# Masking the decay sums in spare rows, and three smaller moves, in the first stage of a four-stage kernel

**Profiler page.** How to read it: one execution, slowest core, us unless ns; L and a number is a source line. 1 busy time by engine, 2 the same in 40 slices (tenths; PEclk the granted TensorE clock), 3 DMA queues, 4 the chain that set the end, 5 groups by cost and what they waited for, 6 DMA issues and landing times.

```text
span 248.8 us, 4330 instructions; the slowest of 8 cores (247.2 to 248.8 us)
## 1 busy us (share of the span) xinstructions
PE 229.1 (92%) x1532; PEld 188.7 (76%) x1532; DVE 169.2 (68%) x362; ACT 155.7 (63%) x307; POOL 134.6 (54%) x172
## 2 busy tenths in 40 slices
PE   7799999997899999999898999989999699999992
PEld 7788878886576576667586554668999599999991
DVE  3686389778678888877475332482548876775785
ACT  6556877535636887875257988846786176468430
POOL 5125573636508777767850545576655265785502
PEclk9999999999999999999999999999999979999998
DMA  6898200000000000007994000000006333360001
GB/s 140 256 335 281 79 1 3 0 3 0 0 3 0 1 0 0 1 3 207 314 326 169 0 0 3 1 3 0 1 3 253 120 137 111 142 256 0 3 1 42
DMA packets 3333, 19.88 MB, mean 80 GB/s; under 512 B 1008, under 2 KB 1264, under 8 KB 2032
## 3 DMA queue, kind: packets, MB, share of 16 engines
q1 hardware_dynamic: 3312, 19.61, 23.5%
HBM read 19.34 MB, written 0.26 MB: 79 GB/s over the span
## 4 chain that ended last, share of the span: by engine, by line
PE 57%; DVE 17%; ACT 13%; issue 5%; POOL 4%; DMA 3%; SPq 0%; POOLq 0%; ACTq 0%; DVEq 0%
PE ffn_bank L83 8%; PE ffn_bank L85 7%; PE ffn_bank L84 7%; PE attn_bank L83 5%; PE attn_bank L85 4%; PE attn_bank L84 4%; PE attn_bank L1212 3%; PE attn_bank L1194 3%; DMA attn_staged<-w 3%; ACT ffn_h_hi L1420 2%; ACT ffn_relu L1406 2%; PE attn_bank L96 2%; DVE ffn_pair L508 2%; ACT ffn_square L1410 1%; DVE ffn_relu L1497 1%
## 5 line engine op out<-in xcount | busy, mean ns | idle before, releaser
L85 PE MATMUL ffn_bank<-ffn_xT_hi,all_w_lo 128*128 128x256 f32 (+2 forms) x136 | 39.6, 291 | 0.0
L324 POOL TENSOR_TENSOR all_w_lo<-all_w,third_w_hi 128x512 fp32r<-128x512 f32 x16 | 22.5, 1438 | 14.7 <-ACT third_w_hi L320 14.7
L324 POOL TENSOR_TENSOR all_w_lo<-all_w,ffn_w_hi 128x512 fp32r<-128x512 f32 x16 | 22.1, 1410 | 13.2 <-ACT ffn_w_hi L320 13.2
L459 ACT ACTIVATE ffn_h_hi<-ffn_h 128x512 fp32r<-128x512 f32 x15 | 9.5, 632 | 27.2 <-DVE ffn_h L553 27.2
L85 PEld LDWEIGHTS ffn_bank<-ffn_xT_hi,all_w_lo 128*128 128x128 f32 (+1 forms) x136 | 26.1, 192 | 0.6
L1369 POOL TENSOR_TENSOR ffn_h_lo<-ffn_h,ffn_h_hi 128x512 fp32r<-128x512 f32 x14 | 18.1, 1295 | 6.6 <-ACT ffn_h_hi L1420 6.6
L83 PE MATMUL ffn_bank<-ffn_xT_hi,ffn_w_hi 128*128 128x256 f32 x64 | 18.9, 296 | 2.3 <-DVE ffn_h L553 2.3
L964 POOL TENSOR_TENSOR attn_at<-attn_at,attn_tri 128x256 f32<-128x256 f32 (+1 forms) x12 | 10.9, 916 | 17.4 <-ACT attn_at L1023 17.4
L84 PE MATMUL ffn_bank<-ffn_xT_lo,ffn_w_hi 128*128 128x256 f32 x64 | 18.7, 292 | 0.0
L556 DVE TENSOR_TENSOR ffn_h_lo<-ffn_h,ffn_h_hi 128x512 fp32r<-128x512 f32 x15 | 11.2, 745 | 10.5 <-ACT ffn_h_hi L459 10.5
L83 PE MATMUL ffn_bank<-ffn_xT_hi,third_w_hi 128*128 128x256 f32 x64 | 18.0, 281 | 0.0
(11 more groups left out here) (387 smaller groups left out, 763.6 us busy)
## 6 DMA issues: line engine op xcount, KB each, us to landing
all_w<-w SPq DMA_DIRECT2D x8, 1536.0 KB, 8.4
all_w<-w SPq DMA_DIRECT2D x1, 3216.0 KB, 19.4
attn_staged<-w SPq DMA_DIRECT2D x3, 512.0 KB, 8.6
all_w<-w SPq DMA_DIRECT2D x1, 1024.0 KB, 21.0
all_x<-x SPq DMA_DIRECT2D x2, 256.0 KB, 3.3
attn_staged<-w SPq DMA_DIRECT2D x1, 280.0 KB, 6.8
out<-all_x SPq DMA_DIRECT2D x2, 128.0 KB, 1.8
all_carry<-carry SPq DMA_DIRECT2D x1, 0.5 KB, 10.5
```

What stands on the lines that cost most here:

```text
L85: return pe.matmul(out, w_lo, x_hi, start=False, stop=stop, skip_group_check=True)
L324: return eng.tensor_tensor(self.lo[:, at, cols], self.staged[:, at, cols], self.hi[e % len(self.hi)][:, cols], ALU.subtract)
```

**Starting point.**

| what | value |
|---|---|
| median of 3 runs | 250.5 us (250.1 to 254.26) |
| the profiled execution | 250.52 us, span of its slowest core 248.8 us |
| TensorE busy (PE) | 229.1 us, 92% of the span |
| VectorE (DVE), ScalarE (ACT), GpSimd (POOL) busy | 169.2, 155.7, 134.6 us |
| chain that ended last, by engine | PE 57%, DVE 17%, ACT 13%, issue 5%, POOL 4%, DMA 3% |
| granted clock of TensorE, by core | 0.987 to 0.999 |

**Task.**

```python
def segsum(x):                       # x: (..., L) -> (..., L, L)
    ...
    s = jnp.cumsum(xx, axis=-2)      # entry [i,j] = sum x[j+1..i]
    return jnp.where(tri, s, -jnp.inf)

def ssd_chunked(x, A, B, C, chunk):
    L = jnp.exp(segsum(A))
    Y_diag = jnp.einsum('bclhn,bcshn,bhcls,bcshp->bclhp', C, B, L, x)
    ...
    Y_off = jnp.einsum('bclhn,bchpn,bhcl->bclhp', C, new_states, jnp.exp(A_cumsum))
    return (Y_diag + Y_off).reshape(b, s, h, p)

def mamba3_forward(u, in_proj_w, out_proj_w, D, dt_bias, A_log, ...):
    proj = jnp.einsum('bsd,ed->bse', layer_norm(u, ln_w, ln_b), in_proj_w)
    ...                              # z, x, B, C, dt are columns of proj
    y = ssd_chunked(x, dA, B, C, CHUNK)
    y = y + x * D[None, None, :, None]
    y = y * jax.nn.silu(z_flat)
    return u + jnp.einsum('bse,de->bsd', y, out_proj_w)
```

**Change tried.** The mask leaves TensorE's separate product. The sums (`cum`) and their negatives (`less`) fill only 32 of 128 partitions; the upper 64 partitions, which were zero, now hold rows of 0 and -2^100, and the selecting matrix (`sel`) holds in its upper 64 partitions a matrix of intervals, so the mask comes with the products that are made anyway. GpSimd builds the rows and the intervals, ScalarE spreads them to the 16 groups of `sel`. The high parts of the z weights are made by VectorE (early, before EL) in place of ScalarE (after G). D times x is added by transposes in place of plain products with the identity. The last part of the fold moves from before the chunk loop into its third chunk.

```diff
@@ RouteConst
     def build(self, pool):
...
+        pool.memset(self.above[:, :], 1.0).then_inc(self.s_zero, 1)
...
+    def build_intervals(self, pool):
+
+        half = self.above[P // 2:P, :]
+        pool.wait_ge(self.s_zero, 4)
+        pool.affine_select(out=half, in_=half, compare_op=ALU.is_ge, fill=0.0, base=-1,
+                           pattern=[[1, P]], channel_multiplier=-1).then_inc(self.s_zero, 1)
+        pool.wait_ge(self.s_zero, 5)
+        pool.affine_select(out=half, in_=half, compare_op=ALU.is_ge, fill=0.0, base=P // 2,
+                           pattern=[[-1, P]], channel_multiplier=1).then_inc(self.s_zero, 1)
+        pool.wait_ge(self.s_zero, 6)
+
     def spread(self, act):
         act.wait_ge(self.s_pick, 2)
-        act.activation(self.sel[:, :, :], self.pick[:, :].unsqueeze(2).broadcast_to([P, E2, P]), ACT.Copy)\
+        act.activation(self.sel[0:P // 2, :, :], self.pick[0:P // 2, :].unsqueeze(2).broadcast_to([P // 2, E2, P]), ACT.Copy)\
+           .then_inc(self.s_sel, 1)
+
+    def spread_intervals(self, act):
+        act.wait_ge(self.s_zero, 6)
+        act.activation(self.sel[P // 2:P, :, :], self.above[P // 2:P, :].unsqueeze(1).broadcast_to([P // 2, E2, P]), ACT.Copy)\
            .then_inc(self.s_sel, 1)
@@ order of the steps
             yield "RA", 0
+            yield "WL", 0
             yield "EL", 0
...
             yield "G", 0
-            yield "WL", 0
...
             yield "M", 3
-            yield "FOLD", 2
@@ GpSimd
             pool.memset(cum[:, :].bitcast(F32), 0.0).then_inc(const, 1)
-            pool.memset(never[:, :].bitcast(F32), 0.0).then_inc(zeroed, 1)
-            pool.wait_ge(zeroed, 3)
-            pool.affine_select(out=never[:, :], in_=never[:, :], compare_op=ALU.is_ge, fill=-1e30, base=0,
-                               pattern=[[1, P]], channel_multiplier=-1).then_inc(const, 1)
+            pool.memset(less[:, :].bitcast(F32), 0.0).then_inc(const, 1)
+            NEVER = -2.0 ** 100
+            for done, mask, base, to_l in ((6, cum, -1, 1), (7, less, P // 2, -1)):
+                pool.wait_ge(const, done)
+                rows_ = mask[P // 2:P, :].rearrange("p (t l) -> p t l", t=NT)
+                pool.affine_select(out=rows_, in_=rows_, compare_op=ALU.is_ge, fill=NEVER, base=base,
+                                   pattern=[[0, NT], [to_l, P]], channel_multiplier=-to_l).then_inc(const, 1)
+            pool.wait_ge(const, 8)
@@ ScalarE
-                    act.activation(less[:, :], cum[:, :], ACT.Copy, scale=-1.0).then_inc(sems["less"], 1)
+                    act.wait_ge(sems["const"], 6)
+                    act.activation(less[0:2 * E2, :], cum[0:2 * E2, :], ACT.Copy, scale=-1.0).then_inc(sems["less"], 1)
...
-                if what == "G":
-                    split_hi(range(FIRST, FIRST + 2))
@@ VectorE
                 if what == "WL":
+                    if t == 0:
+                        for n in range(FIRST, FIRST + 2):
+                            dve.wait_ge(w_landed[LANDS[n]], 16)
+                            dve.tensor_copy(w_hi[:, PIECES[n]], staged[:, PIECES[n]]).then_inc(sems["w_hi"], 1)
                     split_lo(range(FIRST + 2 * t, FIRST + 2 * t + 2))
...
                     dve.tensor_tensor(y2[:, :, :], y1[:, :, :] if t else yd, zs[:, :, tok], ALU.mult)\
                        .then_inc(sems["y2"], 1)
+                    if t == 2:
+                        folded.fold(dve, 2)
@@ TensorE
                 if what == "EL":
                     out = claim(pe, "el", t)
-                    pe.matmul(out[:, :], ident_r[:, :], never[:, :].unsqueeze(1).broadcast_to([P, HEADS, P]),
-                              start=True, stop=False, skip_group_check=True)
...
                     for i in range(HEADS):
                         pe.matmul(out[:, i * P:(i + 1) * P], sel[:, heads_.start + i, :], cum[:, tokens],
-                                  start=False, stop=False, skip_group_check=True)
+                                  start=i == 0, stop=False, skip_group_check=True)
@@
                     for f in range(KI):
                         pe.matmul(out[:, f * P:(f + 1) * P], skip(t)[:, f * P:(f + 1) * P], ident[:, :],
-                                  start=f == 0, stop=False, skip_group_check=True)
+                                  start=f == 0, stop=False, is_transpose=True, skip_group_check=True)
```

More of the change, by code:

```diff
@@ L277, in __init__ @@
         self.pick = c.sb("route_pick", [P, E2])
+        self.above = c.sb("mask_intervals", [P, P])
         self.sel = c.sb("route_sel", [P, E2, P], F32R)
@@ L1683, in mamba @@
         et = c.sb("et", [P, KI, TOK])
-        never, ident_r = c.sb("never", [P, P], F32R), c.sb("ident_r", [P, P], F32R)
         xdec = c.sb("xdec", [P, NT - 1, INNER])
@@ L1851, in _ @@
                                pattern=[[-1, P]], channel_multiplier=1).then_inc(const, 1)
+            pool.wait_ge(const, 4)
+            route_const.build_intervals(pool)
             for n in range(HALVES):
@@ L1923, in _ @@
             act.wait_ge(ident_ready, 3)
-            act.activation(ident_r[:, :], ident[:, :], ACT.Copy).then_inc(sems["sel"], 1)
             route_const.spread(act)
@@ L1927, in _ @@
                .then_inc(sems["sel"], 1)
+            route_const.spread_intervals(act)
             split_hi(range(1))
@@ L1970, in _ @@
                     act.wait_ge(sems["cum"], 1)
-                    act.activation(less[:, :], cum[:, :], ACT.Copy, scale=-1.0).then_inc(sems["less"], 1)
+                    act.wait_ge(sems["const"], 6)
+                    act.activation(less[0:2 * E2, :], cum[0:2 * E2, :], ACT.Copy, scale=-1.0).then_inc(sems["less"], 1)
                     take_bc(range(2, NT))
-                if what == "G":
-                    split_hi(range(FIRST, FIRST + 2))
                 if what == "M" and t == 0:
+                    act.wait_ge(sems["w_hi"], FIRST + 2)
                     split_hi(range(FIRST + 2, len(PIECES)))
@@ L2218, in _ @@
                     out = claim(pe, "el", t)
-                    pe.wait_ge(sems["sel"], 2)
-                    pe.wait_ge(sems["const"], 6)
-                    pe.matmul(out[:, :], ident_r[:, :], never[:, :].unsqueeze(1).broadcast_to([P, HEADS, P]),
-                              start=True, stop=False, skip_group_check=True)
-                    pe.wait_ge(route_const.s_sel, 1)
+                    pe.wait_ge(sems["sel"], 1)
+                    pe.wait_ge(sems["const"], 8)
+                    pe.wait_ge(route_const.s_sel, 2)
                     pe.wait_ge(sems["cum"], 1)
```

**Forecast.** The prediction took TensorE to set the pace around the change, with VectorE waiting 1.52 us for it in the chunk loop. Terms 1.8 + 0.5 - 0.3 = 2.0 us saved gave 248.4 us, range 247.4 to 249.9.

**After the run.** Change in run time: -0.51%.

| | before | after |
|---|---|---|
| median of 22 runs each | 250.26 us | 249.08 us |
| ratio, 95% interval | 1 | 0.9949 (0.993 to 0.9967) |
| span of the slowest core in the profile | 248.8 us | 247.2 us |
| spans of the eight cores | 247.2 to 248.8 us | 245.5 to 247.2 us |
| granted clock by core | 0.987 to 0.999 | 0.981 to 0.989 |

The change makes the kernel 0.5% faster, about 1.3 us of 250.26 by the ratio (the two medians lie 1.18 us apart). A few runs in which a die was disturbed are left out of the ratio.

The account below looks back on a forecast made before the run.

Parts of the forecast that it names:

- The mask: Before the chunk loop: eight mask products of 0.24 us leave TensorE's queue on the path, 1.9 us, counted as 1.8.
- The transposes: D times x in the chunk loop: four transposes save 0.46 us a chunk, about 0.5 us on the path.
- The fold in the third chunk: Third chunk on VectorE: 1.21 us and two small steps go where 1.52 us were idle, about 0.3 us lost.
- the three terms: The forecast's sum: 1.8 us from mask products, 0.5 from D times x, less 0.3 for the fold.
- The z weights: Two more copies on VectorE, idle 4.14 us before the z weights' low parts: cost nothing, and relieve ScalarE's queue.
- The rival: Masks on GpSimd overrun 3.56 us by 2 or more, delaying norms and scores: near 251.5 us; no separate chance given.

**Why the prediction was right in sign and where it missed.**

The prediction was 248.4 us, 2.0 us less than before, in a range of 247.4 to 249.9. Measured were 249.08 us, about 1.3 us less (ratio 0.9949, interval 0.993 to 0.9967). The main cause: the eight mask products that left TensorE are worth 1.78 us, and the transposes 1.41 us; the fold in the third chunk, moved first and alone, gives back 1.15 us; and then a fall of TensorE's clock before the last chunk, on five of eight cores, takes up to 1.24 us of what is left from the core on which it fell furthest.

Marks below are the end of the changed stage, counted from a core's first projection product, on an undisturbed core, that is one whose clock stayed at 1.00: 53.30 us before, 51.24 after.

- **The mask, forecast at 1.8 us: right.** Putting the mask products back into the changed kernel delayed the first chunk's result, and all after it, by 1.78 us, and made the kernel 250.65 us, slower than the one before (ratio 1.0035).
- **The transposes, forecast at 0.5 us: right for their own step, 1.41 us in the changed kernel.** Four transposes take TensorE 0.45 us less than the plain products in the first chunk. But putting the plain products back into the changed kernel cost 1.41 us. The 0.45 us decide who comes first, VectorE with the low part of the first chunk's result or GpSimd with its second split of w2. In the changed kernel VectorE starts 0.11 us ahead and takes 0.70 us; with the plain products it comes second and takes 1.47 us.
- **The fold in the third chunk, forecast at 0.3 us lost: 1.15 us when moved alone.** This is the step that failed most plainly: the sum took the 1.21 us that the fold needed in its old place, where GpSimd was idle. In the new place GpSimd splits w2 at that time, and the fold takes 2.30 us. Moved alone into the kernel before, it cost 1.15 us on undisturbed cores and 2.1 us of the whole kernel (1.0084). With GpSimd's split put off to the fourth chunk, it took 1.22 us in the very same place, and VectorE's step behind it came 1.08 us earlier, 0.40 us after TensorE's product for it had ended (49.56 and 49.16), near the 0.3 forecast.
- **Both misses have one mechanism.** VectorE operations that read two tensors from SBUF were held up while a GpSimd operation ran that reads SBUF as well: 2.30 us instead of 1.21, and 1.47 or 1.63 instead of 0.70. For the fold the run with the split put off shows it; for the low part it is read from the timelines, where no run moved the split. The Trainium skill, page "SBUF — State Buffer", section "SBUF: two separate sides", states it: VectorE and GpSimd share a pair of ports, a VectorE operation with two SBUF inputs needs it against a GpSimd operation that reads SBUF, and whoever starts first keeps it for the whole instruction. The trace agrees: the split ended at 49.75 and the fold at 50.83, 1.08 us later, near the 1.21 us that it takes alone. By that rule the collision could have been forecast, as GpSimd's split already stood in that place in the trace before (51.41, in the rows below).
- **The clock: not foreseen.** Beyond the three terms, TensorE's wait for the last chunk's low part grew from 1.58 to 2.48 us. Behind it five of eight cores made the last output products at a granted clock of 0.50 to 0.59 (1.00 is 2.4 GHz, 0.50 is 1.2), and twelve products took 2.5 us instead of 1.4, from the first start to the last, where it was lowest. Eight idle products put into that wait kept all eight cores at 1.00, moved the latest core's end of the stage from 52.48 to 51.29 us, and gave 0.9921, 2.0 us less than before; by the ratios that is 0.7 us better than the changed kernel, with intervals that just overlap. Masks, transposes and z weights are not needed for the fall: it came as well with the fold moved alone, after the same wait of 2.48 us.
- **Why the sum still came near.** An undisturbed core ends the stage 2.06 us earlier, against 2.0 forecast. What a part is worth depends on the order in which the parts are taken. With the fold first, the mark goes from 53.30 to 54.45 (fold moved), 52.65 (masks and z weights too) and 51.24 (transposes too): 1.15 lost, 1.80 and 1.41 gained. With the fold last, masks, z weights and transposes together gain 2.20 (51.10), of which some 0.4 would be the transposes' if the mask is worth 1.78 there too, an estimate; the fold's move then loses 0.14. This order is near the forecast's 1.8, 0.5 and 0.3, but not for its reason. The idle time did not take the fold in: the move freed the first chunk's low part of one collision with GpSimd (0.70 us instead of 1.63, and the third chunk's result 1.29 us earlier) and brought the fold into another. That the two nearly cancel was not foreseen, so the 2.0 us was right there by luck; the clock then took part of it.
- **The z weights, forecast at nothing.** Masks and z weights together gained 1.80 us in the kernel with the fold moved, and the masks 1.78 when taken out of the changed kernel, which leaves next to nothing for the z weights, an estimate; they were not tried alone.
- **The rival did not come.** The masks on GpSimd did not overrun: their two selections took 0.66 and 0.63 us, and GpSimd was still idle for 2.52 us before the norms' root.

The kernel before, core 0: the first chunk's low part (44.47) beside the first group of splits, which already cost it 1.48 us, and the split (51.41) that stood in the idle time of the third chunk.

```profile
42.87 4.22 POOL L1868 TENSOR_TENSOR all_w_lo<-all_w,all_w_hi 128x512 fp32r<-128x512 f32 x3 [4.00 <-ACT all_w_hi L1920]
44.47 1.48 DVE L2149 TENSOR_TENSOR attn_y_lo<-attn_past_hi,attn_y_hi 128x512 fp32r<-128x512 f32 x1
...
51.27 0.69 DVE L2138 TENSOR_TENSOR attn_past_hi<-attn_staged,attn_zs 128x512 f32<-128x512 f32 x1
51.41 1.69 POOL L1868 TENSOR_TENSOR all_w_lo<-all_w,all_w_hi 128x512 fp32r<-128x512 f32 x1
```

With the fold back in its old place the whole kernel took 0.994 of the time before, not to be told from the changed kernel's 0.9949. The kernel with GpSimd's split put off and the idle products in the wait, both at once, was not tried.

**What to carry to other kernels.**

An operation moved into idle time takes its old duration along only if the other engines do there what they did at the old place: look for GpSimd work at the new place before a VectorE operation with two SBUF inputs is put there. Where two engines start within tenths of a microsecond of one another, a small gain ahead of them can be worth three times its size, or be lost. What one part of a change is worth can depend on the others, so try it both alone and taken out of the whole. And where a change lets TensorE wait longer, read its granted clock behind the wait on every core; here eight idle products into a spare bank held it.

**What was not expected of the hardware.**

In the changed kernel TensorE's clock fell to half after a wait of 2.48 us on five cores and not on the three others that waited as long in the same execution. In the other kernels with this wait it fell on four (plain products back), five (mask products back) and six (fold moved alone); after 2.04 us (fold back) on five, after 2.38 us (split put off) on five, after 1.58 us (the kernel before) on none. Why these cores and not the others, no run here shows. The kernel's time is that of its slowest core, so one core that falls can be enough to lengthen it.
